# A four-part transformer block: other orders of work in its first stage, at the end of attention and in the fp8 product

**Profiler page.** How to read it: one execution, slowest core, us unless ns; L and a number is a source line. 1 busy time by engine, 2 the same in 40 slices (tenths; PEclk the granted TensorE clock), 3 DMA queues, 4 the chain that set the end, 5 groups by cost and what they waited for, 6 DMA issues and landing times. The chain is left out here.

```text
span 1002.3 us, 14054 instructions
## 1 busy us (share of the span) xinstructions
PE 811.5 (81%) x4732; PEld 389.1 (39%) x4732; DVE 824.7 (82%) x1265; ACT 680.7 (68%) x1145; POOL 320.3 (32%) x512
## 2 busy tenths in 40 slices
PE   7203076588999999999778999999999999998655
PEld 3002054345666666666522333332333233322122
DVE  5988877489999999999566888889888988887774
ACT  3668658536678787786835777776777677767465
POOL 4342400300244334334343333333333333333123
PEclk9755597599999999999967999999999999999867
DMA  8403140000010110011940322232332232000077
GB/s 298 173 1 104 64 167 3 0 1 1 1 32 2 32 33 6 28 32 30 127 66 1 72 41 41 42 42 41 42 41 41 41 41 41 2 2 2 18 205 114
DMA packets 49528, 51.91 MB, mean 52 GB/s; under 512 B 7600, under 2 KB 38320, under 8 KB 48944
## 3 DMA queue, kind: packets, MB, share of 16 engines
q1 hardware_dynamic: 44080, 46.42, 19.8%
q0 software_dynamic: 5376, 4.59, 3.0%
HBM read 34.34 MB, written 16.25 MB: 50 GB/s over the span
## 5 line engine op out<-in xcount | busy, mean ns | idle before, releaser
L1382 DVE TENSOR_REDUCE mem<-ps 128x2 f32<-128x1024 f32 x256 | 305.6, 1221 | 63.6 <-PE ps L1115 58.5
L976 ACT ACTIVATE mem<-ps 128x512 f32<-128x512 f32 x512 | 280.7, 612 | 108.4 <-PE ps L1096 105.2
L1096 PE MATMUL ps<-mem 99*128 99x512 bf16 x512 | 181.4, 387 | 6.3 <-ACT mem L976 3.5
L1115 PE MATMUL ps<-mem 96*128 96x512 bf16 x512 | 158.3, 392 | 14.9 <-DVE mem L1382 14.7
L1131 PE MATMUL ps<-mem 128*32 128x512 f32 x1024 | 137.1, 610 | 0.0
L1096 PEld LDWEIGHTS ps<-mem 99*128 99x128 bf16 x512 | 49.1, 97 | 168.4 <-ACT mem L976 108.2
L1286 DVE TENSOR_TENSOR mem<-mem 128x1024 f32<-128x1024 f32 x64 | 82.9, 1296 | 0.0
L1285 DVE TENSOR_TENSOR mem<-mem 128x1024 f32<-128x1024 f32 x64 | 77.9, 1217 | 0.2
L1072 PE MATMUL ps<-mem 128*128 128x128 f32 x512 | 71.7, 283 | 5.5 <-ACT mem L925 5.5
L1115 PEld LDWEIGHTS ps<-mem 96*128 96x128 bf16 x512 | 46.5, 99 | 62.0 <-DVE mem L1382 26.9
L1063 PE MATMUL ps<-mem 128*128 128x512 bf16 x256 | 66.5, 383 | 4.7 <-DVE mem L1350 4.6
(11 more groups left out here) (245 smaller groups left out, 1372.7 us busy)
## 6 DMA issues: line engine op xcount, KB each, us to landing
mem<-q_parts SPq DMA_DIRECT2D x96, 128.0 KB, 4.1
q_parts<-mem SPq DMA_DIRECT2D x24, 256.0 KB, 2.9
mem<-in_x SPq DMA_DIRECT2D x4, 1024.0 KB, 11.9
mem<-in_L_ffn_w_gate SPq DMA_DIRECT2D x4, 1024.0 KB, 14.5
mem<-in_L_ffn_w_up SPq DMA_DIRECT2D x4, 1024.0 KB, 6.7
mem<-in_L_ffn_w_down SPq DMA_DIRECT2D x4, 1024.0 KB, 5.7
out<-mem SPq DMA_DIRECT2D x16, 256.0 KB, 3.1
out<-mem POOLq DMA_DIRECT2D x16, 256.0 KB, 3.6
```

Of the source, the lines that this page charges most:

```text
L976: act.activation(PT[:, g % 2 * TB + n // G, n % G, :], ST[:, BANKS[n], :], ACT.Exp, scale=HD ** -0.5).then_inc(e_ok, 1)
L1096: pe.matmul(ST[:, BANKS[n], :], KS[0:ROWS, d, k, t * P:(t + 1) * P], QS[0:ROWS, d, G * k + j, :], start=True, stop=True).then_inc(st_ps, 1)
L1115: ins = pe.matmul(SM[use(g, c)][:, h, :], QS[0:KROWS, d, G * k + 2 * (c % 2) + h, t * P:(t + 1) * P], KS[0:KROWS, d, k, :], start=True, st ...
L1382: v.tensor_reduce(MX[:, g % 2, 2 * (c % 2):2 * (c % 2) + 2, c // 2:c // 2 + 1], SM[use(g, c)], AX.X, ALU.max, negate=True).then_inc(mx_ok, 1)
```

**Timings so far.**

| what | us |
|---|---|
| median of 3 runs | 1003.85 |
| lowest to highest | 1002.93 to 1006.18 |
| the profiled execution | 1004.22 |
| its span in the profile | 1002.3 |

**Reference program.**

```python
x = x + L0_xattn(ctx, layernorm(x))   # sim = Q K^T, threshold at the 153rd largest of each row,
                                      # sigmoid(sim) * mask, symmetrised, mixed with layernorm(x) by gamma
x = x + L0_ffn(layernorm(x))          # act_quant and ternary weights (w_gate, w_up, w_down), silu(gate) * up, Hadamard
x = x + L1_xattn(layernorm(x), ctx, ctx)   # 32 query heads on 8 key/value heads of width 16, softmax
x = x + L1_ffn(layernorm(x), weight)  # e4m3 rounding of rows and weight by one absolute maximum each, 512x512 product

def weight_quant(w):
    scale = 1.0 / jnp.clip(jnp.mean(jnp.abs(w)), EPS)
    return jnp.clip(jnp.round(w * scale), -1.0, 1.0) / scale
def _L0_xattn_ref(h, adj_raw, Wq, Wk, gamma_raw):   # h: ctx 4x512x128, adj_raw: layernorm(x) 4x512x512
    k = max(1, int(n * TOP_K_RATIO))                # 0.3
    threshold = jax.lax.top_k(sim, k)[0][:, :, -1:]
    A = jax.nn.sigmoid(sim) * (sim >= threshold)
    return (1.0 - gamma) * adj_raw + gamma * (A + jnp.swapaxes(A, -1, -2)) * 0.5
```

**Change tried.** In `prepare`, the PSUM copies of the first weight go from VectorE to ScalarE; the first guess of the thresholds is made in two parts; statistics of x, of the weights' scale and of the affine map move between the counts; the loop of five more counts with its check goes away and one check stays; the graph's masks are all made before the first addition. In the drain, the value groups of the last units are put between the scores (`drained`), the sums of unit NG-2 have a PSUM bank of their own, the fp8 weight's maximum is taken in four pieces in the last four head steps and its rounding starts a step earlier, and the last statistics are taken in three column ranges rather than two. In `fp8_product`, all scaled tiles have a buffer of their own, ScalarE makes six of them ahead, and the first two and last two tiles are rounded singly. The order of the loads of the context and of x changes too.

```diff
-    def shared(k):
-
-        return k >= 2 * NG and k % 2 == 1
+    def by_scalar(k):
+
+        return k < NG or k >= 2 * NG and k % 2 == 1
...
             total(0)
             turned(0, range(4))
-            worst(0)
-            worst(1)
+            worst()
             turned(0, range(4, 8))
             total(1)
+            graph(0, (0, 1))
             turned(1, range(4))
-            graph(0)
+            graph(0, (2, 3))
+            turned(1, range(4, 8))
             graph(1)
-            turned(1, range(4, 8))
             total(2)
             graph(2)
             graph(3)
...
             def counted(k):
-                act.wait_ge(thr_ok, k + 1)
+                act.wait_ge(thr_ok, k + 1 if k == 0 else k + 2)
                 for i in range(SHARED, NT):
+                    if k == 0 and i == SPLIT:
+                        act.wait_ge(thr_ok, 2)
                     act.activation(SGN, SIM[:, i, :], ACT.Sign, bias=nthr[:, i:i + 1], accum_out=signs[:, i:i + 1])
                     ins = act.drain()
                 ins.then_inc(sg_ok, 1)
...
+            def evacuate(n, few):
+                for at in few:
+                    k = n * NG + at
+                    act.wait_ge(trn, k + 1)
+                    act.activation(dest(n, ORDER[n][at]), ps[:, 4 + k % 4, :].bitcast(BF16), ACT.Copy).then_inc(ev_a, 1)
 
             ctx_copied(0)
             queries(0)
...
             sims(3)
             act.wait_ge(gam_ld, 16)
             act.activation(m["GAM"][:, 1:2], m["GAM"][:, 0:1], ACT.Tanh, scale=0.5).then_inc(gam_ok, 1)
-            magnitudes(0, (0, 1))
+            magnitudes(0, (0, 1, 2))
             counted(0)
-            magnitudes(0, (2,))
+            magnitudes(0, (3,))
+            act.wait_ge(kp_ok, 1)
+            tanhs(range(0, 3))
             counted(1)
-            magnitudes(0, (3,))
+            act.wait_ge(ws_ok, 1)
+            ternary(0, (0,))
             counted(2)
-            act.wait_ge(ws_ok, 1)
-            ternary(0, (0, 1))
+            ternary(0, (1,))
             ternary(0, (2, 3))
+            evacuate(0, range(4))
+            tanhs(range(3, 8))
             magnitudes(1, (0, 1))
-            act.wait_ge(kp_ok, 1)
-            tanhs(range(0, 8))
+            evacuate(0, range(4, 8))
             magnitudes(1, (2, 3))
             tanhs(range(8, NT))
             act.wait_ge(ws_ok, 2)
             ternary(1, (0, 1))
             ternary(1, (2, 3))
+            act.wait_ge(ab, 1)
+            magnitudes(2, (0, 1))
             deviations(0)
-            act.wait_ge(ab, 1)
-            magnitudes(2, (0, 1, 2, 3))
+            magnitudes(2, (2, 3))
             deviations(1)
             act.wait_ge(ws_ok, 3)
             ternary(2, (0, 1))
             deviations(2)
             ternary(2, (2, 3))
             deviations(3)
-            for k in range(2 * NG, 3 * NG):
-                if shared(k):
-                    act.wait_ge(trn, k + 1)
-                    act.activation(dest(2, k % NG), ps[:, 4 + k % 4, :].bitcast(BF16), ACT.Copy).then_inc(ev_a, 1)
+            evacuate(2, range(1, 8, 2))
...
+            def guess(n):
+
+                few = slice(0, SPLIT) if n == 0 else slice(SPLIT, NT)
+                v.wait_ge(rs_ok, n + 1)
+                v.tensor_tensor(dev[:, few], var[:, few], rstd[:, few], ALU.mult)
+                v.drain()
+                v.scalar_tensor_tensor(out=thr[:, few], in0=dev[:, few], scalar=0.528, in1=mv[:, few, 0],
+                                       op0=ALU.mult, op1=ALU.add)
+                v.drain()
+                v.tensor_scalar(nthr[:, few], thr[:, few], -1.0, None, ALU.mult).then_inc(thr_ok, 1)
+
+            def spread(few):
+
+                v.drain()
+                for i in range(few.start, few.stop):
+                    v.bn_aggr(mv[:, i, :], st[:, i, :])
+                v.drain()
+                v.tensor_scalar(var[:, few], mv[:, few, 1], 1e-30, None, ALU.add).then_inc(var_ok, 1)
+
             ctx_copied(1)
             keys(0)
+            x_stats(0, (0, 1))
             keys(1)
             ctx_copied(3)
-            x_stats(0)
+            x_stats(0, (2, 3))
             sim_stats(0)
             keys(2)
             x_stats(1, (0, 1))
...
             keys(3)
             x_stats(1, (2, 3))
             sim_stats(2)
+            spread(slice(0, SPLIT))
+            x_stats(2)
             sim_stats(3)
-            v.drain()
-            for i in range(NT):
-                v.bn_aggr(mv[:, i, :], st[:, i, :])
-            v.drain()
-            v.tensor_scalar(var, mv[:, :, 1], 1e-30, None, ALU.add).then_inc(var_ok, 1)
-            x_stats(2)
-            x_stats(3)
-            v.drain()
-            for i in range(NT):
-                v.bn_aggr(mvx[:, i, :], stx[:, i, :])
-            v.drain()
-            v.tensor_scalar(varx, mvx[:, :, 1], EPS, None, ALU.add).then_inc(xvar_ok, 1)
-            v.wait_ge(rs_ok, 1)
-            v.tensor_tensor(dev, var, rstd, ALU.mult)
-            v.drain()
-            v.scalar_tensor_tensor(out=thr, in0=dev, scalar=0.528, in1=mv[:, :, 0], op0=ALU.mult, op1=ALU.add)
-            v.tensor_scalar(dt, dev, -1.0, None, ALU.mult)
+            spread(slice(SPLIT, NT))
             v.memset(cold, TARGET)
-            v.tensor_scalar(slo, dev, 1.0 / 600, None, ALU.mult)
-            v.tensor_scalar(shi, dev, 1.0 / 40, None, ALU.mult)
-            v.drain()
+            guess(0)
...
             for k in range(COUNTS):
                 if k < COUNTS - 1:
-                    v.tensor_scalar(nthr, thr, -1.0, None, ALU.mult).then_inc(thr_ok, 1)
+                    if k:
+                        v.tensor_scalar(nthr, thr, -1.0, None, ALU.mult).then_inc(thr_ok, 1)
                     count(k, SHARED)
                     if k == 0:
+                        v.tensor_scalar(dt, dev, -1.0, None, ALU.mult)
+                        v.tensor_scalar(slo, dev, 1.0 / 600, None, ALU.mult)
+                        v.tensor_scalar(shi, dev, 1.0 / 40, None, ALU.mult)
+                    advance(k)
+                    if k == 0:
+                        x_stats(3)
+                        v.drain()
+                        for i in range(NT):
+                            v.bn_aggr(mvx[:, i, :], stx[:, i, :])
+                        v.drain()
+                        v.tensor_scalar(varx, mvx[:, :, 1], EPS, None, ALU.add).then_inc(xvar_ok, 1)
+                    if k == 1:
+                        weight_scale(0)
                         x_affine()
-                    if k == COUNTS - 2:
-                        weight_scale(0)
-                    advance(k)
                 else:
                     count(k, NT)
             v.drain()
             limit = int(np.float32(20.0).view(np.int32))
             v.tensor_reduce(bad[:, 0:1], off2, AX.X, ALU.max).then_inc(bad_ok, 1)
-            v.wait_ge(bad_ps, 1)
-            v.tensor_reduce(bad[:, 1:2], ps[:, 0, 0:P], AX.X, ALU.max)
-            v.drain()
-            with v.If(v.value_load(bad[0:1, 1:2].bitcast(I32)) > limit):
-                with v.Fori(0, MORE):
-                    v.drain()
-                    advance(1)
-                    count(1, NT)
-                v.drain()
-            v.drain()
-            v.tensor_reduce(bad[:, 2:3], off2, AX.X, ALU.max).then_inc(bad_ok, 1)
...
-                if i < 4:
-                    evacuate(0, i)
-                elif 6 <= i < 10:
-                    evacuate(0, i - 2)
-            v.drain()
-            weight_scale(1)
+                if i == NT - 2:
+                    weight_scale(1)
...
             masked(0)
             masked(1)
-            for at in range(4):
-                evacuate(1, at)
+            masked(2)
+            masked(3)
+            evacuate(1, range(4))
             add(0)
-            masked(2)
+            evacuate(1, range(4, 8))
             deviation(0)
-            for at in range(4, 8):
-                evacuate(1, at)
             add(1)
             weight_scale(2)
-            masked(3)
+            add(2)
             deviation(1)
-            add(2)
+            add(3)
             deviation(2)
-            add(3)
             deviation(3)
...
+    OUTS = lambda w: ps[:, 3, :] if w == NG - 2 else ps[:, 7, :]
...
-                    if after(w, 1):
+                    if w == NG - 2:
+                        pe.wait_ge(mx_ok, 8 * NG)
+                    elif w == NG - 1:
+                        pe.wait_ge(av_ok, NG - 2)
+                    elif after(w, 1):
...
-                        if quot and (t, j) in ((0, 1), (0, 3), (1, 3)):
+                        if head and quot and (t, j) in ((0, 1), (0, 3), (1, 3)):
                             late({(0, 1): 1, (0, 3): 2, (1, 3): 3}[t, j])
+                        if not head:
+                            drained(u, G * t + j)
                     if u == 2 and t == 1:
                         normal_turned(NT - 1)
-                    if quot and t == 2:
```

(208 more changed lines are left out.)

14 lines of the change are left out of this document (8 added, 6 removed).

**After the run.** Run time went down by 1.6%.

The changed kernel takes 988.27 us (median of 4 runs, 986.84 to 988.88); beside it the kernel before took 1004.29 us (1002.93 to 1006.18). The ratio is 0.9837, with a 95% interval of 0.9817 to 0.9857. The profiled execution took 988.88 us, its span is 986.8 us, 15.5 us less than before's 1002.3.

What follows compares the result with a forecast made beforehand. No single engine was taken as the bound: three places had gaps, with VectorE busiest in the first. Gains of 15 + 5 + 5 = 25 us from 1003.85 gave 979.0 us, range 968.0 to 991.0 us.

Steps and rivals of the forecast that it cites:

- slack in three places, none full: First stage, attention's drain and fp8 product: in none does one engine work without gaps; 15 + 5 + 5 us saved.
- the first stage's gain, 15 us: `prepare`: 7.8 us leave VectorE's chain, and earlier ternary chunks take about 8 us from TensorE's 41.4 us of waiting.
- 7.8 us off VectorE's chain: `prepare`: eight PSUM copies at 681 ns each leave VectorE, 5.4 us, and the first of two count checks, 2.4 us.
- an estimated 8 us from ternary chunks made earlier: First stage: first weight's ternary form starts between the counts, cutting about 8 us of TensorE's 41.4 us wait for ScalarE.
- some 7 us each: First stage: early ternary form and masking all four batches at once move next weight's loads, sums and transposes forward.
- the copies: First stage: eight PSUM copies leave VectorE, 5.4 us, and cost ScalarE 8.1 us in stretches where it waited.
- the drain, 5 us: Attention's end: 4.99 us value-matmul block behind last exponential shrinks to about 1.2, saving 3.8; fewer-column statistics save about 1.
- only moved: Drain: the maximum of the fp8 weight changes place only; no gain or cost counted for it.
- the fp8 product, 5 us: `fp8_product`: VectorE's eight pairs have gaps for late scaled tiles; tiles six ahead and single end tiles save 5 us.
- The way to the other side: ScalarE orders first stage, 8.1 us of copies delay ternary chunks, drain interleaving delays exponentials: about 1008 us; slower 0.03.

**Why the direction and the range were right, and the size was not.**

**The main cause.** The change is 16.0 us faster (1004.29 to 988.27 us, ratio 0.9837), and three separate stages bring it. Given one stage each, the kernel before became about 10.5 us faster with the new first stage (993.84 against 1004.55 us), 5.5 us with the new fp8 product (998.98) and 2.4 us with the new attention (1002.34). In the first stage, the largest, most came from TensorE's order. The last transposes of the second weight used to stand behind the graph of the second batch, at 141.98 us; now they begin at 130.74. They free the buffers into which the third weight is loaded, so its sum comes 8.7 us earlier (144.57 instead of 153.29 us), and everything behind it with it. Putting that order back alone cost 6.6 us by the medians (994.85 us), 4.8 us by the ratios (the kernel before ran 1.5 us slower beside that run), and 6.3 of the 7.3 us that the stage had gained behind its first mask.

**Right: slack in three places, none full.** I had said that in no place one engine works without gaps, and that each would give something. The changed kernel has all but the same busy time (VectorE 821.3 us against 824.7) and 15.5 us less span.

**Wrong: the size and the reason of the first stage's gain, 15 us.** I had added 7.8 us off VectorE's chain (5.4 for eight copies, 2.4 for a check) and an estimated 8 us from ternary chunks made earlier. The stage gave 8.9 us in the profiled run. On VectorE's own chain, up to the first mask, only 1.5 us came out (118.76 to 117.21 us), and all of it because the first count began 3.1 us earlier; from the first count to the first mask the way grew from 77.00 to 78.54 us. Its pieces, in us:

| piece of VectorE's chain | before | after |
|---|---|---|
| first to second count | 10.37 | 13.41 |
| second to third count | 11.76 | 11.73 |
| third to fourth count | 10.31 | 15.19 |
| fourth count to first pick | 14.02 | 12.64 |
| first pick to first mask | 30.54 | 25.57 |

The copies and the check did leave: the last two rows are 6.4 us shorter. But the statistics of the last batch of x moved in between the first two counts, 3.9 us with their aggregation, and a second guess of thresholds too. Behind the third count VectorE waited 2.57 us for ScalarE, whose third counts now stood behind a ternary chunk, where it had waited 0.22:

```profile
70.19 0.17 DVE L622 TENSOR_SCALAR mem<-mem 128x7 f32<-128x7 f32 x1 [0.22 <-ACTq L392]
```

and the small operations from there to the fourth count took 6.53 us instead of 4.01 (three more operations, for a weight's scale, stood among them before), with GpSimd's scaling of x now beside them. I had counted what was taken off this chain and not what was put on it; the diff showed the statistics, the guess and the chunk. That the first count begins earlier goes with the statistics that left the way to it; the loads are in a new order there as well, and no run parts the two.

The estimated 8 us were nearly met by 7.3 us behind the first mask, but for another reason, and that the stage still gave 8.9 us is in part luck. It was not the ternary chunks of the first weight: ScalarE was done with them at 84.3 us, before at 87.1, and this lead is no more than that of the first count. With the first chunk put back behind the counts the kernel took 986.72 us, not more than 988.27. I had said that the next weight's loads, sums and transposes move forward by some 7 us each, and gave this chunk and the masks in one go as the reason. For the third weight's sum it came so, 8.7 us; the second weight's sum came only 2.1 us earlier (105.46 against 107.58 us). What moved the third weight was the order of transposes and graph on TensorE, which my forecast does not name: with that order put back, and the masks still in one go, 1.0 of the 7.3 us was left.

**Half right: the copies.** That they are worth moving held: with the eight copies back on VectorE the kernel took 992.01 us, 3.7 more by the medians and 2.1 by the ratios. I had priced them by their own time, 5.4 us. In the timelines a pick with a copy takes 1.96 us and one without 1.36, so eight take 4.8 us of the chain, and the first mask came 3.9 us later with them. They also hold up the next weight's loads: ScalarE then waited 14.32 us for one of them, which cost nothing more, as the part behind the first mask stayed at 64.18 us.

**Too high: the drain, 5 us.** Behind the last exponential the way to the product fell from 11.39 to 7.61 us, 3.8 us. I had forecast 3.8 us from the value matmuls and 1 us from statistics of fewer columns. ScalarE's wait for the last values fell by 3.2 us and the way from the last addition on GpSimd to the product by 0.6 (4.85 to 4.24 us). These are ScalarE's last copy of the sums in the kernel before and in the changed one:

```profile
943.19 0.60 ACT L991 ACTIVATE mem<-ps 128x512 f32<-128x512 f32 x1 [4.37 <-PE ps L1131]
...
934.03 0.60 ACT L1011 ACTIVATE mem<-ps 128x512 f32<-128x512 f32 x1 [1.18 <-PE ps L1155]
```

The block of value matmuls, which I had put behind the last exponential, had begun 0.7 us ahead of its end (938.12 against 938.83), so less of it was to be had than its 4.99 us. And I had said that the maximum of the fp8 weight is only moved. It moved from the drain, where it took 2.28 us at 917.34 and VectorE soon waited 5.08 us for TensorE, into the last four steps with heads. There VectorE has less room: in the kernel before it was busy for 141.49 of the 160 us from 760 to 920, which end with these steps, and TensorE waits for its row maxima (14.7 us over the span). VectorE's timeline of the changed kernel has the fourth piece between row maxima of the last head step:

```profile
908.43 2.35 DVE L1432 TENSOR_REDUCE mem<-ps 128x2 f32<-128x1024 f32 x2
...
910.69 0.67 DVE L1457 TENSOR_REDUCE mem<-mem 128x1 f32<-128x512 bf16 x1
```

The lead over the kernel before, read at each unit's addition on GpSimd, was 7.90 us ahead of these steps and 6.65 us behind them: 1.25 us lost for four pieces of 0.67. From the last row maximum to the last exponential it then took 0.7 us more. Value groups stand between the scores there, which is likely the reason; no run tests it alone. The new attention alone gave about 2.4 us. Another 1.0 us of the lead went between 182 and 760 us in steps of 0.2 to 0.4 us; with the new first stage alone the same way grew by 0.7 us (727.56 against 726.89), and these runs do not say why.

**Right: the fp8 product, 5 us.** It gave 5.7 us in the trace and 5.5 alone, and for the reason forecast. From the first rounding to the end of the last VectorE took 33.6 us instead of 36.6 (943.76 to 977.34; before 954.23 to 990.82): the waits for ScalarE in between, 3.9 us before, are gone, and the four tiles rounded singly cost some of it back. Behind it 2.0 us less were needed, since the last rounding is one tile and not two, and the first rounding began 0.7 us sooner after the product's first instruction.

**The way to the other side.** I had feared that ScalarE orders the first stage and that its added copies delay it. The copies cost ScalarE nothing that shows: with them on VectorE the part behind the first mask was 64.18 us, with them on ScalarE 64.46.

**What to carry to other kernels.**

Where buffers are reused, look for the instruction that frees one, and put it ahead of work on which less hangs: here the new order of 64 transposes and two graphs, whose last 32 transposes take 1.95 us together, was worth 5 to 7 us, because a load, a sum and a scale hang on them. In a forecast, make two lists for the engine on the path, what leaves it and what comes to it; work "only moved" can cost when it moves from a drain into a nearly full loop (1.25 us for 2.7 us of work here). And when stages follow each other behind a barrier of data, cut the change by stage: here three runs gave 10.5, 5.5 and 2.4 us, 18.4 in sum, and the whole 16.0, equal within the intervals.

**What the runs showed of the hardware.**

Small operations of VectorE are not always small. While GpSimd scaled x, from 63.75 to 75.83 us in its timeline of the changed kernel,

```profile
63.75 12.08 POOL L497 TENSOR_SCALAR mem<-mem 128x512 f32<-128x512 f32 x16 [8.68 <-DVEq L589]
```

VectorE's operations on 16 values per partition took up to 0.84 us, and before it began 0.18:

```profile
60.22 0.18 DVE L668 TENSOR_TENSOR mem<-mem 128x16 f32<-128x16 f32 x1
...
73.50 0.84 DVE L652 TENSOR_TENSOR mem<-mem 128x16 f32<-128x16 f32 x1
74.42 0.68 DVE L654 TENSOR_TENSOR mem<-mem 128x16 f32<-128x16 f32 x1
75.01 0.83 DVE L659 TENSOR_TENSOR mem<-mem 128x16 f32<-128x16 f32 x1
```

Not each of them paid: one at 75.77 took 0.16 us. The 16 operations from a sum of counts to the next threshold took 3.19 us behind the second count, ahead of the scaling (58.38 to 61.57), and 6.44 us behind the third (72.47 to 78.91). In the kernel with the first ternary chunk put behind the counts they began earlier, with more of the scaling beside them, and took 7.41 us (68.52 to 75.93).

The counts that VectorE ran in the same stretch kept their time, 0.74 us as without GpSimd:

```profile
66.48 0.74 DVE L642 TENSOR_SCALAR_CACHE_REDUCE mem<-mem 128x512 bf16<-128x512 f32 x1
```

The Trainium skill, "SBUF — State Buffer", section "Who interferes with whom", says that a VectorE instruction with two SBUF inputs contends with a GpSimd instruction that reads SBUF, and names tensor_scalar among the operations that can take the shared pair of ports, but not its form that also writes out its accumulator. The trace agrees in both: 0.84 us against 0.18 for operations with two inputs, and 0.74 us throughout for the counts, which write out their sums. The same shows the other way round at the end: GpSimd's addition of a quotient took 2.70 us beside VectorE's last weight operation,

```profile
928.94 2.28 DVE L1487 TENSOR_TENSOR mem<-mem 128x2048 bf16<-128x2048 f32 x1
929.10 2.70 POOL L1321 TENSOR_TENSOR mem<-mem 128x256 f32<-128x256 f32 x1 [7.83 <-DVE mem L1451]
```

and 0.72 us at the unit before it. It is not on the path there, since the last unit's values were still being summed.

The start of the program also moves from run to run. Kernels with the same instructions up to there began their first count at 37.41 us (the new first stage alone) and 38.67 us (the changed kernel), and were still 1.0 us apart at the first feed-forward instruction (180.65 and 181.67 us). Three more kernels with this start began at 37.08 to 37.42 us, so the changed kernel's trace is the late one. A stretch from one point to another of the same trace is the safer measure for effects of a microsecond.
